# A graph attention kernel: the transfers of xhat, outputs and probabilities in another order, quotients three slots behind

**Trace summary.** One profiled execution on the slowest core, in us unless ns is written; L12 is line 12 of the kernel. 1 busy time (PEld: TensorE's weight loads), 2 busy tenths in 40 slices (PEclk: granted clock), 3 DMA queues, 4 the chain that ended last, 5 costly groups with the idle time before them and its releaser, 6 DMA issues.

```text
span 550.4 us, 17259 instructions
## 1 busy us (share of the span) xinstructions
PE 504.8 (92%) x5142; PEld 417.6 (76%) x5142; DVE 469.1 (85%) x2323; ACT 443.3 (81%) x1816; POOL 127.4 (23%) x204
## 2 busy tenths in 40 slices
PE   8998897887999989899998989989898999999986
PEld 7776776765887878688787878868786887888774
DVE  5687697967899899889989989889997998887796
ACT  3567687786697969879796997879798797989885
POOL 5411021212122222212222222222222221111131
PEclk9999999999899999989999999999999999999999
DMA  8424465656577667767766775776667566644311
GB/s 256 155 88 153 132 222 164 214 194 210 168 231 232 222 214 231 231 184 231 233 221 219 239 226 174 234 234 221 219 230 233 172 197 213 193 154 149 107 59 58
DMA packets 111959, 106.19 MB, mean 193 GB/s; under 512 B 12448, under 2 KB 97312, under 8 KB 111904
## 3 DMA queue, kind: packets, MB, share of 16 engines
q1 hardware_dynamic: 111904, 105.56, 59.6%
HBM read 55.84 MB, written 49.68 MB: 192 GB/s over the span
## 4 chain that ended last, share of the span: by engine, by line
SPq 30%; DMA 27%; PE 18%; DVE 8%; issue 7%; ACT 1%; DVEq 0%
DMA out_rows<-out_blocks 14%; SPq L425 12%; DMA probs_rows<-probs_blocks 10%; SPq L454 7%; PE G_ps L906 7%; SPq L401 6%; PE S_ps L975 4%; SPq L416 3%; DMA probs_moved<-probs_rows 3%; PE S_ps L927 2%; DVE probs L737 2%; PE PT_ps L959 2%; PE PT_ps L943 2%; SPq L393 1%; ACT probs L538 1%
## 5 line engine op out<-in xcount | busy, mean ns | idle before, releaser
L538 ACT ACTIVATE probs<-probs,negmax 128x128 f32<-128x128 f32 x532 | 206.1, 397 | 0.0
L737 DVE CUSTOM_DVE_ANT_0 probs<-S_ps,bias 128x128 f32<-128x128 f32 x768 | 166.1, 285 | 17.7 <-PE S_ps L927 17.4
L553 ACT ACTIVATE probs_blocks<-probs,negmax 128x128 f32<-128x128 f32 x236 | 92.0, 392 | 77.2 <-DVE negmax L737 67.1
L509 POOL TENSOR_TENSOR w_raw<-w_raw,x_ring 128x384 f32<-128x384 f32 x63 | 64.0, 1017 | 312.7 <-DVE w_raw L757 312.7
L906 PE MATMUL G_ps<-h_hi,w_hi 128*128 128x512 f32 x288 | 119.6, 415 | 0.0
L906 PE MATMUL G_ps<-h_hi,w_lo 128*128 128x512 f32 x288 | 118.6, 412 | 0.0
L906 PE MATMUL G_ps<-h_lo,w_hi 128*128 128x512 f32 x288 | 117.2, 407 | 0.0
L538 ACT ACTIVATION_READ_ACCUMULATOR probs<-probs,negmax 128x1 f32 x532 | 104.9, 197 | 0.0
L927 PEld LDWEIGHTS S_ps<-qk 32*128 32x128 f32 x1536 | 50.9, 189 | 38.0 <-issue 36.6
L927 PE MATMUL S_ps<-qk 32*128 32x128 f32 x1536 | 63.7, 294 | 15.7 <-DVE h_lo L676 10.4
L943 PE MATMUL PT_ps<-probsT,v 128*32 128x128 f32 x1512 | 54.7, 277 | 20.2 <-DVE probsT L778 13.9
(11 more groups left out here) (60 smaller groups left out, 725.6 us busy)
## 6 DMA issues: line engine op xcount, KB each, us to landing
probs_rows<-probs_blocks SPq DMA_DIRECT2D x59, 256.0 KB, 3.1
probs_moved<-probs_rows SPq DMA_DIRECT2D x236, 64.0 KB, 2.0
out_dram<-w_raw SPq DMA_DIRECT2D x63, 192.0 KB, 2.9
x_ring<-in_x_dram SPq DMA_DIRECT2D x61, 192.0 KB, 2.8
out_rows<-out_blocks SPq DMA_DIRECT2D x29, 384.0 KB, 3.3
w_raw<-out_rows SPq DMA_DIRECT2D x116, 96.0 KB, 2.2
xhat_rows<-xhat_blocks SPq DMA_DIRECT2D x26, 384.0 KB, 2.5
xhat_moved<-xhat_rows SPq DMA_DIRECT2D x104, 96.0 KB, 2.7
```

What stands on the lines that cost most here:

```text
L509: nc.gpsimd.tensor_tensor(y[:, place, :], y[:, place, :], x_ring[:, bass.ds(at, D)], ALU.add).then_inc(y_ready, 1)
L538: last = nc.scalar.activation(p, p, ACT.Exp, bias=negmax[:, e, j * KC + m:j * KC + m + 1], scale=TURN, accum_out=rowsum[:, e, m * HC + j:m ...
L553: last = nc.scalar.activation(blocks[:, j, :, :], probs[:, a, j, 0, :].rearrange("p (c e) -> p c e", c=HC), ACT.Exp, bias=negmax[:, a, j * ...
L737: last = nc.vector.tensor_tensor_reduce(probs[:, a, j, m, :], S_ps[:, j, m * N:(m + 1) * N], bias[(z.par + 1) % 2][:, z.s, :], 1.0, LARGES ...
```

**Old kernel.**

| | us |
|---|---|
| median of 3 runs | 551.3 (549.48 to 551.71) |
| the profiled execution's own time | 552.24 |
| its span in the profile | 550.4 |
| TensorE busy in the span | 504.8 (92%) |
| VectorE busy | 469.1 (85%) |
| ScalarE busy | 443.3 (81%) |
| GpSimd busy | 127.4 (23%) |
| TensorE busy in 200 to 300 / 300 to 400 us | 94.53 / 94.22 |
| VectorE busy in the same | 90.91 / 91.17 |
| ScalarE busy in the same | 84.64 / 84.06 |
| mean busy share of the DMA engines in the same | 0.69 / 0.68 |

**Computes.**

```python
def reference(x, adj, Wq, bq, Wk, bk, Wv, bv, beta):   # x 64x128x384, adj 64x128x128, 12 heads of 32
    h = jnp.maximum(_layernorm(x, axis=-1), 0.0)
    q, k, v = _split_heads(h @ Wq + bq), _split_heads(h @ Wk + bk), _split_heads(h @ Wv + bv)
    scores = jnp.einsum('bhqd,bhkd->bhqk', q, k) / jnp.sqrt(32.)
    adj_e = adj[:, None, :, :]
    scores = scores + beta * adj_e
    scores = jnp.where(adj_e > 0, scores, -9e15)
    probs = jax.nn.softmax(scores, axis=-1)
    out = jnp.einsum('bhqk,bhkd->bhqd', probs, v)
    return x + out.transpose(0, 2, 1, 3).reshape(64, 128, 384)
```

**Change tried.**

- SyncE: the read of out_rows is issued in the even slot that follows the write instead of behind the write in the same odd slot; out_blocks, the source of the write, becomes two buffers, one of them the space of xhat, which is free by then. The writes of xhat's rows move from slots 1 and 3 to 2 and 0 (of the next group), their reads from 2 and 0 to 3 and 1. The loads of x and adj stand last in the slot, behind the writes of the probabilities and the outputs.
- The quotient is taken three slots behind the product instead of two, and stands first in VectorE's slot.
- TensorE: scores stand first in every slot; in slot 0 (opening) probabilities times values comes behind the first stretch of projections, and in slot 3 (closing) the second stretch comes ahead of values.
- ScalarE takes over the store of the sixth q/k unit from VectorE, and cuts h_hi ahead of the copies of probsT. VectorE adds the bias to v and transposes the probabilities later in the slot.
- The loop covers groups 4 to 11 instead of 2 to 11; groups 2 and 3 do the same steps unrolled.

```diff
+STORE_Q = [[], [], [], [5]]
-STORE_V = [[], [], [], [5]]
-    FIRST_LOOP, LAST_LOOP = 2, NG - 5
+    FIRST_LOOP, LAST_LOOP = 4, NG - 5
+    X_GROUPS = 2
-        out_blocks = sb("out_blocks", [P, HC * SIX])
+        out_blocks = [xhat[:, 0:2, :].rearrange("p s d -> p (s d)"), sb("out_blocks", [P, HC * SIX])[:, :]]
-                self.moved = [2] * (not self.F and 4 * (n - 1) + s - 4 >= 0) + [2, 1] * first_f
+                self.moved = [3] * (4 * (n - 1) + s - 5 >= 0 and (first_f or not self.F)) + [2, 1] * first_f
+                self.pairs_before = 4 * (n - 1) + s - 2 > 0
+                self.first_f = first_f
-                self.scores_first = self.A and self.P and s > 0
+                self.closing = self.P and s == GROUP - 1
+                self.opening = self.P and s == 0
...   (SyncE, slot)
-                load_ahead(z)
-                if not (z.static and not 1 <= z.groups(0) <= NG - 3):
-                    if z.s % 2 == 1:
-                        sp.wait_ge(xhat_ready, order(z.count(2)) + 1)
-                        write_rows(z.s // 2)
-                    if z.s == 2:
-                        sp.wait_ge(rows_written[0], 16 * z.groups(0))
-                        read_blocks(0)
+                xhat_here = not (z.static and not 1 <= z.groups(0) <= NG - 3)
+                if xhat_here and z.s == 2:
+                    sp.wait_ge(xhat_ready, order(z.count(2) - 1) + 1)
+                    write_rows(0)
                 if z.M and z.s == 0:
+                    sp.wait_ge(xhat_ready, order(z.count(1) + GROUP - 1) + 1)
+                    write_rows(1)
+                if xhat_here and z.s == GROUP - 1:
+                    sp.wait_ge(rows_written[0], 16 * z.groups(0))
+                    read_blocks(0)
+                if z.M and z.s == 1:
                     sp.wait_ge(rows_written[1], 16 * z.groups(-1))
                     read_blocks(1)
+                if z.W and z.s % 2 == 0 and z.pairs_before or z.first_f:
+                    half = z.s // 2
+                    sp.wait_ge(out_rows_written, 16 * z.pairs_written())
+                    for b in range(HC):
+                        ...
+                        sp.dma_start(goes, came).then_inc(out_blocks_moved[half], 16)
                 if z.W and z.s % 2 == 1:
+                    half = 1 - z.s // 2
                     sp.wait_ge(outT_stored, z.o + 1)
-                    sp.dma_start(out_rows[1 - z.s // 2, :, :], out_blocks[:, :]).then_inc(out_rows_written, 16)
+                    sp.dma_start(out_rows[half, :, :], out_blocks[half]).then_inc(out_rows_written, 16)
                 if z.Q:
                     sp.wait_ge(probs_ready[0], z.a + 1)
                     sp.dma_start(probs_rows[z.s % 2, :, :], probs_blocks[:, :]).then_inc(probs_rows_written, 16)
...
-                if z.W and z.s % 2 == 1:
-                    sp.wait_ge(out_rows_written, 16 * (z.pairs_written() + 1))
-                    for b in range(HC):
-                        ...
-                        sp.dma_start(goes, came).then_inc(out_blocks_moved[1 - z.s // 2], 16)
+                load_ahead(z)
...   (ScalarE, slot)
                 if z.Q:
                     exponentials_ahead(z)
+                if z.M:
+                    high_part(z)
+                if z.P:
+                    for u in STORE_Q[z.s]:
+                        store_qk(z, u)
                 if z.E and not z.F:
                     store_probsT(z, 1)
...
-                if z.M:
-                    high_part(z)
...   (VectorE, store_outT)
-                    if z.s % 2 == 0 and started(z.pairs_written()):
-                        dve.wait_ge(out_rows_written, 16 * z.pairs_written())
+                    if z.s % 2 == 0 and started(z.pairs_written() - 1):
+                        dve.wait_ge(out_rows_written, 16 * (z.pairs_written() - 1))
...   (VectorE, slot)
-                if z.F and z.A:
-                    mask(z)
+                for d in z.moved[:1]:
+                    quotient(z, d)
                 if z.O and not z.F:
                     reciprocals(z)
-                if z.scores_first:
+                if z.A:
                     mask(z)
                 if z.O:
                     store_outT(z)
-                if z.A and not z.F and not z.scores_first:
-                    mask(z)
                 if z.M:
                     transpose_blocks(z)
...
-                for d in z.moved:
+                for d in z.moved[1:]:
                     quotient(z, d)
-                if z.A:
+                if z.F and z.A:
                     add_bv(z)
-                if z.R:
-                    transpose_probs(z)
...
                     if n == 0 and z.P and not first:
                         mask_terms(z)
+                        if z.A and not z.closing:
+                            add_bv(z)
...
                     mask_bias(z)
+                if z.R:
+                    transpose_probs(z)
                 if z.T and z.P and not first and (z.E or not z.A):
                     low_part(z)
...
-                if z.P and not first:
-                    for u in STORE_V[z.s]:
-                        store_qk(z, u)
+                if z.A and z.closing:
+                    add_bv(z)
...   (TensorE, slot)
-                if z.A and z.scores_first:
+                if z.A:
                     scores(z)
-                if z.O:
+                if z.O and not z.opening:
                     probs_times_v(z)
-                if z.A and not z.scores_first:
-                    scores(z)
                 if z.P:
                     for part in STRETCH_1[z.s]:
                         project(z, *part)
+                if z.O and z.opening:
+                    probs_times_v(z)
+                if z.closing:
+                    for part in STRETCH_2[z.s]:
+                        project(z, *part)
                 if z.A:
                     values(z)
...
-                if z.P:
+                if z.P and not z.closing:
                     for part in STRETCH_2[z.s]:
                         project(z, *part)
```

More of the change, by code:

```diff
@@ L47 @@
 STRETCH_2 = [[(0, 7, 9), (1, 0, 4)], [(2, 2, 9)], [(3, 7, 9), (4, 0, 5)], [(5, 3, 9)]]
+STORE_0 = [[], [], [2], []]
 STORE_1 = [[], [1], [], [4]]
+STORE_Q = [[], [], [], [5]]
 STORE_2 = [[0], [], [3], []]
-STORE_0 = [[], [], [2], []]
-STORE_V = [[], [], [], [5]]
 WARM = [8, 2, 2, 3, 7]
@@ L176, in gnn_attention @@
         qk_in_psum = sem("qk_in_psum")
-        qk_stored_act, qk_stored_dve = sem("qk_stored_act"), sem("qk_stored_dve")
+        qk_stored = sem("qk_stored")
         mask_ready, bias_ready = sem("mask_ready"), sem("bias_ready")
@@ L215, in __init__ @@
                 n = 2 * i + off if self.static else FIRST_LOOP
-                self.X = n < FIRST_LOOP
-                self.M = FIRST_LOOP <= n <= NG - 2
+                self.X = n < X_GROUPS
+                self.M = X_GROUPS <= n <= NG - 2
                 self.T = self.X or self.M
@@ L269, in units @@
                 return 12 * self.i + (QK_UNITS * self.off + u)
[L271 to L277, removed]
             def moved_before(self):
@@ L425, in slot @@
                         sp.dma_start(goes, came).then_inc(probs_blocks_moved[(z.s - 1) % 2], 16)
-                load_ahead(z)
-                if not (z.static and not 1 <= z.groups(0) <= NG - 3):
-                    if z.s % 2 == 1:
-                        sp.wait_ge(xhat_ready, order(z.count(2)) + 1)
-                        write_rows(z.s // 2)
-                    if z.s == 2:
-                        sp.wait_ge(rows_written[0], 16 * z.groups(0))
-                        read_blocks(0)
-                if z.M and z.s == 0:
+                xhat_here = not (z.static and not 1 <= z.groups(0) <= NG - 3)
+                if xhat_here and z.s == 2:
+                    sp.wait_ge(xhat_ready, order(z.count(2) - 1) + 1)
+                    write_rows(0)
+                if z.M and z.s == 0:
+                    sp.wait_ge(xhat_ready, order(z.count(1) + GROUP - 1) + 1)
[4 more added lines that the diff above has]
+                if z.M and z.s == 1:
                     sp.wait_ge(rows_written[1], 16 * z.groups(-1))
                     read_blocks(1)
+                if z.W and z.s % 2 == 0 and z.pairs_before or z.first_f:
+                    half = z.s // 2
+                    sp.wait_ge(out_rows_written, 16 * z.pairs_written())
+                    for b in range(HC):
+                        came = out_rows[half, :, b * SIX:(b + 1) * SIX].rearrange("(j p) n -> p j n", j=HC)
+                        goes = out_moved[b * HD:(b + 1) * HD, half, :].rearrange("p (j n) -> p j n", j=HC)
+                        sp.dma_start(goes, came).then_inc(out_blocks_moved[half], 16)
                 if z.W and z.s % 2 == 1:
+                    half = 1 - z.s // 2
                     sp.wait_ge(outT_stored, z.o + 1)
-                    sp.dma_start(out_rows[1 - z.s // 2, :, :], out_blocks[:, :]).then_inc(out_rows_written, 16)
```

(31 more changed lines are left out.)

**Outcome.** Change in run time: -3.3%.

The changed kernel takes 532.57 us (530.35 to 538.08, 4 runs) against 551.5 us before (549.48 to 554.47, 4 runs): a ratio of 0.9667, 95% interval 0.9582 to 0.9753. The profiled execution has a span of 530.6 us, before 550.4.

A forecast was written before the change was run, and what follows sets the result against it. It took TensorE as nearly the bound, held up by SyncE's single transfer queue. Waits of 7.2 + 4.6 = 11.8 us in 200 make about 24 us in 400; 13 us return: 551.3 - 13 = 538 us, range 526 to 551.

The forecast's parts named there:

- the wait that the forecast put first: SyncE's queue, 200 to 400 us: 17.3 us waiting for the write of out_rows before its read, said to be taken away.
- two edits that it named beside it: SyncE's slots: about the same share of issues in each, and row loads behind the probabilities' write; no size given.
- the wait at the read of out_rows: SyncE's queue: the read goes out one slot after its write, when that has landed, removing 17.3 us of wait.
- the row loads fill the wait for the probabilities' write: SyncE's queue: row loads stand behind that write and fill the wait for it, 19.6 us before; no gain given.
- each slot has about the same share of issues: SyncE's queue: after the change every slot issues about the same share of transfers; no gain given.
- the main step: SyncE's queue: deferring the read of out_rows by one slot takes away its 17.3 us wait for the write.
- only about 11.3 us of 200 can come back: TensorE, 200 to 400 us: nearly the bound, busy 94.53 and 94.22 of each 100 us, so only 11.3 us recoverable.
- a little over half of 24 us: TensorE's waits, about 24 us between 100 and 500 us: a little over half, 13 us, expected back.
- The two waits of the sum: TensorE, 200 to 400 us: 7.2 us for probsT plus 4.6 us for h_lo, 11.8 us together.
- the opening slot, slot 0, starts its scores with no product ahead of them: TensorE, opening slot: scores without a product ahead keep part of the 4.6 us wait for h_lo; no separate size.
- ScalarE can bear the store of qk: ScalarE, busy 84 of 100 us, can bear VectorE's qk store at 686 ns, once in a group.
- The rival: Scores heading every slot wait for h_lo, the late quotient delays mask: 1 us more per group, 565 us; slower chance 0.15.

**Why the prediction was right, and where a step of it was not.**

The forecast was 538 us, in 526 to 551, and faster; measured were 532.57 us. The direction and the place (SyncE's list of transfers holding up TensorE) hold, and the size lies within the range. Three of the steps do not hold, and that the size came out near is in part luck: the wait that the forecast put first bought nothing by itself, and two edits that it named beside it, without a price, brought the gain.

**The main cause.** SyncE issues every transfer in one order, at about 0.45 us each, and waits in it for writes to memory before it may issue their reads. Before, that list was the longest loop of the kernel: its queue and the transfers were 57% of the chain that ended last, and it stood 36.9 of 200 us in waits for writes. Its issues alone took 137.5 of these 200 us. What opened it was moving xhat's four-read blocks out of the even slots, which had three such blocks, and putting the loads of x and adj where the probabilities' write is landing. These two edits alone, in the kernel before, gave 527.81 us, a ratio of 0.9597, with 5.9 us of such waits left. With the old list and everything else of the change the kernel took 559.46 us (1.0153); with groups 2 and 3 unrolled and nothing else 553.58 us.

**That the change takes away the wait at the read of out_rows, 17.3 us in 200: the step that failed.** The read of out_rows was to be issued one slot after its write instead of right behind it, and this was given as the main removal. With that read put back behind its write the changed kernel took 531.95 us (0.9673), no slower than with it deferred. With the deferral in the kernel before, with no more than the two buffers, the quotients three slots behind and the unrolling that go with it, the kernel took 567.36 us, 4.2% slower: the reads now stood just ahead of the probabilities' write in the longest slot, and the wait for that write went from 19.6 to 39.9 us, as much as both waits before. In this list, which was the bound, the wait that was taken out came back at the next one. (TensorE's granted clock was lower too, 0.963 against 0.991 over the span; what share of the 4.2% that is, no run separates.)

**That the row loads fill the wait for the probabilities' write, and that each slot has about the same share of issues: right, and underrated.** It was named beside the main step. Each half alone gave about 1% (0.9921 and 0.9910), both together 4.0%. Alone, each left a part of the loop closed: with the loads last the queue waited 22.0 us in 200 for xhat's blocks, with the slots even it waited 43.9 us for writes.

**That only about 11.3 us of 200 can come back, and a little over half of 24 us, 13 us in all, does: too small, and spread wrongly.** The medians fell by 18.9 us. (The two waits of the sum, 11.8 us, are also a little more than the 11.3 us that TensorE was idle.) The stretch from 200 to 400 us was taken for 100 to 500 us, and the old list cost most ahead of it: from 60 to 140 us TensorE was idle for 14.6 of 80 us, after the change for 3.1. Fourteen of the 19.4 us in the trace are gained by 152 us. They are the list's: with xhat's transfers and the loads moved and nothing else, 13.1 us are gained by then, with groups 2 and 3 unrolled and nothing else 3.3 us, which are lost again by the end. In the stretch that was read TensorE's busy time rose by 4.6 us (188.75 to 193.4), less than the 6.5 us that 13 us in 400 make, and from 400 to 500 us by 0.2 us: a miss ahead of the stretch and misses in it and behind it stood against each other. Part is the clock: the granted clock of TensorE was 0.991 over the span before and 0.996 after. Worked out on the 504.8 us that TensorE was busy before, that is an estimate of up to 2.5 us; no run separates it.

**That the opening slot, slot 0, starts its scores with no product ahead of them, which keeps part of the wait for h_lo: right that there is a wait, wrong which.** The wait for h_lo, 4.6 us in 200, went. TensorE waits at slot 0 for the sixth q/k store (6.9 us in 200) and for v (6.6 us), because slot 3, the last of a group, now does its last projections ahead of values, and nothing is left to run while v is stored. That ScalarE can bear the store of qk held for its busy time, 90 us in 100, but not for the place of that store, which is now on TensorE's path. With SyncE's new list and the old order of the engines the kernel took 525.58 us (0.9543); with the change whole except for the read put back, on the same chip, 531.95 us (0.9673). The engines' new order costs about 1.2%; the place of the read differs as well in this pair, but moving it within the changed kernel made no difference. With slots 0 and 3 put back in the old order and the rest of the change kept, TensorE was busy for 199.89 of 200 us and a group took 29.9 us instead of 31.1.

**The rival**, scores at the head of the slot and a late quotient making the kernel slower, at 565 us, did not come true for the whole change. Scores at the head of slot 0 did cost, the 1.2% just told, but through the waits for v and for the q/k store and not for h_lo. Quotients first in VectorE's order showed a wait of 0.5 us in 200, and they also stand first in the kernel in which TensorE was busy for 199.89 of 200 us, so they hold nothing up there.

What the Trainium skill says bears on this in three places. "DMA: Bandwidth & Descriptors", section "Two DMAs through the same engine are not ordered", says that the issuing engine has to wait on the first transfer's semaphore before it issues one that reads its bytes; this trace shows what that costs in one list, 3.1 us from issue to landing of the probabilities' write before, and 2.3 us after. The same page of the Trainium skill, section "Issuing engines are not separate DMA queues", calls the time to initiate a transfer usually small beside the transfer. For a single transfer this trace agrees, 0.43 us of issue against 2.0 us to landing for a read of the probabilities; for the list as a whole it was not small, as the issues took 137.5 of 200 us before. The Trainium skill's "Perfetto Trace Analysis", section "DMA Optimizations", says that balancing the transfers over several issuing engines may help where generating the descriptors is the bottleneck; that was not tried here.

**What to carry to other kernels.**

When one engine issues all transfers, write down its list for one period with the issue time of each block and every wait, and compare the longest stretch between two transfers on the path with the slot that it must fit. Move blocks that nobody waits for out of that stretch and behind a write that is landing; here, taking a wait out without shortening the stretch moved it to the next wait. When the queue is open and TensorE is the bound, keep independent products behind every product whose result another engine must store before TensorE can go on.

**What was not expected of the hardware.**

The granted clock of TensorE, which is at 2.4 GHz where it is 1.00, went with the longest single waits of TensorE and not with its idle time in sum. From 200 to 400 us the longest wait of a product for another engine's result was 2.8 us in the kernel with only the read deferred, 2.6 us with the engines' new order and the old list, 2.4 us with groups 2 and 3 unrolled and 1.4 us before; the mean clock over the span was 0.963, 0.970, 0.986 and 0.991 in this order. In the other seven kernels the longest such wait was 1.2 us or less (1.4 us counting waits of the weight loads, in two of them) and the clock 0.996 to 1.000. TensorE's busy time does not order them so: it was 188.2, 189.4, 190.4 and 188.8 of the 200 us in the first four, and 189.9 us with xhat's transfers alone, at a clock of 1.000. This is a reading of one trace of each kernel and was not tested. A kernel that keeps TensorE waiting may so pay a second time, by at most the share that the clock shows.

The write of out_rows landed in 3.3 us in the median before and in 2.5 to 2.6 us after, that of the probabilities in 3.1 and 2.3 us, with more bytes moved per second (193 and 200 GB/s in the mean). Before, the two writes were issued 0.5 us apart (294.47 and 294.94 us); after, 1.3 us apart (276.55 and 277.83). That they disturbed each other is a reading of these rows and was not tested.
